# Routing of two expert layers rebuilt: how tokens are counted, placed and compared with their slots

**Profile.** One profiled execution on the slowest core, in us unless ns is written; L12 is line 12 of the kernel. 1 busy time (PEld: TensorE's weight loads), 2 busy tenths in 40 slices (PEclk: granted clock), 3 DMA queues, 4 the chain that ended last, 5 costly groups with the idle time before them and its releaser, 6 DMA issues. The chain is left out here.

```text
span 1510.4 us, 23738 instructions
## 1 busy us (share of the span) xinstructions
PE 1233.4 (82%) x7901; PEld 975.6 (65%) x7901; DVE 1104.8 (73%) x1857; ACT 931.0 (62%) x1143; POOL 463.0 (31%) x502
## 2 busy tenths in 40 slices
PE   5999997469999994459999995489965389999991
PEld 5899997369999994324343442323324379999991
DVE  6557778559889885616759897456787679989984
ACT  4556554146666663279999972599931056666662
POOL 1030000034455442202321522245330045455444
PEclk9999998569999997679999997689985589999996
DMA  8500001247777773203333330168721357777755
GB/s 310 220 1 1 2 1 45 88 142 246 244 235 249 245 231 126 75 28 140 139 140 139 139 161 6 56 224 287 278 100 56 119 160 252 249 229 250 250 162 177
DMA packets 114600, 234.21 MB, mean 155 GB/s; under 512 B 15192, under 2 KB 86256, under 8 KB 104048
## 3 DMA queue, kind: packets, MB, share of 16 engines
q1 hardware_dynamic: 104816, 208.51, 40.6%
q0 software_dynamic: 8832, 24.13, 4.8%
q10 hardware_dynamic: 896, 0.86, 0.2%
HBM read 179.40 MB, written 54.07 MB: 155 GB/s over the span
## 5 line engine op out<-in xcount | busy, mean ns | idle before, releaser
L1070 ACT ACTIVATE hid_x<-ps_hx,b_sb 128x256 f32<-128x256 f32 x368 | 154.2, 472 | 176.7 <-PE ps_hx L932 176.7
L930 PE MATMUL ps_hx<-rows_hi_x,w_hi_x 128*128 128x256 f32 x736 | 205.7, 279 | 2.8 <-DVE rows_lo_x L1095 2.8
L1445 POOL COPY near<-xn 128x64 f32<-128x64 f32 (+1 forms) x128 | 118.4, 935 | 291.5 <-PE ps_att_enc L1475 171.9
L930 PE MATMUL ps_yx<-w_hi_x,hid_hi_x 128*128 128x256 f32 x736 | 207.5, 282 | 0.0
L932 PE MATMUL ps_hx<-rows_hi_x,w_lo_x 128*128 128x256 f32 x736 | 205.3, 279 | 0.0
L931 PE MATMUL ps_hx<-rows_lo_x,w_hi_x 128*128 128x256 f32 x736 | 205.2, 279 | 0.0
L931 PE MATMUL ps_yx<-w_lo_x,hid_hi_x 128*128 128x256 f32 x736 | 203.8, 277 | 0.0
L932 PE MATMUL ps_yx<-w_hi_x,hid_lo_x 128*128 128x256 f32 x736 | 203.6, 277 | 0.0
L1545 DVE TENSOR_TENSOR edge<-edge,adjT 128x2048 f32<-128x2048 f32 x64 | 147.4, 2322 | 56.7 <-ACT edge L1413 56.6
L1407 ACT ACTIVATE edge<-f,f_half 128x2048 f32 x96 | 185.9, 1987 | 0.0
L1413 ACT ACTIVATE edge<-edge 128x4096 f32<-128x4096 f32 x48 | 172.5, 3601 | 0.0
(11 more groups left out here) (290 smaller groups left out, 2806.4 us busy)
## 6 DMA issues: line engine op xcount, KB each, us to landing
kept_dram<-x SPq DMA_DIRECT2D x32, 1024.0 KB, 3.9
x<-kept_dram SPq DMA_DIRECT2D x32, 1024.0 KB, 4.9
xn<-in_L_ffn_w SPq DMA_DIRECT2D x23, 1024.0 KB, 5.8
xnT<-in_L_ffn_w SPq DMA_DIRECT2D x23, 1024.0 KB, 7.1
xn<-in_L_ffn_W SPq DMA_DIRECT2D x23, 1024.0 KB, 5.5
xnT<-in_L_ffn_W SPq DMA_DIRECT2D x23, 1024.0 KB, 7.2
adj_rows<-in_adj SPq DMA_DIRECT2D x16, 1024.0 KB, 5.4
got_c<-results SPq DMA_DIRECT2D x16, 512.0 KB, 7.9
```

What stands on the lines that cost most here:

```text
L930: nc.tensor.matmul(out, w_hi, x_hi, start=start, stop=False)
L1070: nc.scalar.activation(hid[:, m, :], ps_h[:, m, :], ACT.Relu, bias=b1_sb[:, u, m:m + 1]).then_inc(hid_full, 1)
L1445: nc.gpsimd.tensor_copy(g.near[:, j % g.NEAR, 0:DH], k.xn[:, j, ds((hp * 2 + q) * DH, DH)]).then_inc(near_ready, 1)
```

**Starting point.**

| what | value |
|---|---|
| median of three runs | 1514.29 us (1512.07 to 1514.64) |
| the profiled execution's own time | 1512.46 us |
| its span | 1510.4 us |
| PE, DVE, ACT, POOL busy | 82%, 73%, 62%, 31% |
| mean granted clock of TensorE | 0.896 |
| layer 1, 1159.0 to 1179.3 us (transposes, logits) | PE busy 20.10 of 20.30 us, DVE 4.65, clock 0.50 |
| layer 1, 1179.3 to 1192.4 us (choice, counts, experts of the blocks) | DVE busy 11.19 of 13.10 us, PE 1.22, clock 0.50 |
| four transposes (128x128 f32) in that clock | 1.09 us |
| product of the tile comparison with the lane numbers (128x1472 bf16, DVE L888) | 0.60 us in layer 0, 3.09 us in layer 1 |
| the same with the tile numbers (POOL L910, layer 1) | 2.65 us |
| bf16 matmuls of slots (L788), 64 records | 5.6 us |

**Task.**

```python
# x: 2048 x 256 after layer norm; gate_w: 256 x 8
probs = jax.nn.softmax(x @ gate_w + gate_b, axis=-1)
top_v, top_i = jax.lax.top_k(probs, 2)
# layer 0: shares = softmax(top_v); layer 1: shares = top_v / top_v.sum()
for e in range(8):
    ce = jnp.sum(jnp.where(top_i == e, shares, 0.0), axis=-1)
    h = jax.nn.relu(x @ w1[e] + b1[e])          # 256 -> 1024
    out = out + ce[..., None] * (h @ w2[e] + b2[e])   # 1024 -> 256
```

**Change tried.** The gate's weights, padded to 32 columns, are now the stationary operand: eight matmuls move 512 tokens each, write rows of logits into four groups of 32 partitions, and ScalarE's copy and four transposes bring them back to tokens. All transposes of the input use four buffers. The choice is made from the logits; the shares are computed from the difference of the two largest, beside the counting. The counts over tiles are summed in PSUM by 16 matmuls with a matrix of ones in bf16, and the expert of each block is computed on GpSimd. The comparison with 128 lanes is made in 32 steps on VectorE, each with its matmul behind it, and both tile products are made on VectorE. Constants for this are made at the end of the first phase's GpSimd program. Below are the new lines and their surroundings; removed lines are in the listing above.

```diff
+GE = 32
...
+            (k.gate_w[:, 0, :, 0:E], I["L0_ffn_gate_w"].rearrange("(c p) e -> p c e", p=P)),
+            (k.gate_w[:, 1, :, 0:E], I["L1_ffn_Wg"].rearrange("(c p) e -> p c e", p=P)),
...
+                g.tensor_scalar(k.tile_at[:], k.iota[:, 0:ST], -float(P), None, ALU.mult).then_inc(consts, 1)
+                g.tensor_scalar(k.block_at[:], k.iota[:, 0:NB], float(BLK), None, ALU.mult).then_inc(consts, 1)
+                g.tensor_copy(k.ones_b[:], k.ones[:]).then_inc(consts, 1)
+                g.affine_select(out=k.before_b[:], in_=k.ones[:], compare_op=ALU.is_gt, fill=0.0, base=0,
+                                pattern=[[1, P]], channel_multiplier=-1).then_inc(consts, 1)
+                g.affine_select(out=k.below[:], in_=k.below[:], compare_op=ALU.is_gt, fill=0.0, base=0,
+                                pattern=[[1, E], [-1, E]], channel_multiplier=0).then_inc(consts, 1)
...
+    NX = 4
...
             def _(pe):
...
+                t = nc.tensor
+                def turn(q):
+                    pe.wait_ge(tile_ready, 2 * q + 2)
+                    if q >= NX:
+                        pe.wait_ge(pair_sb, q - NX + 1)
+                    for c in range(KC):
+                        for u in range(2):
+                            ins = t.transpose(ps_xn[:, q % NX, c * 2 * P + u * P:c * 2 * P + (u + 1) * P],
+                                              k.xn[:, 2 * q + u, c * P:(c + 1) * P], k.ident[:])
+                    ins.then_inc(pair_ps, 1)
+                def logits(half):
+                    pe.wait_ge(pair_sb, 4 * half + 4)
+                    for c in range(KC):
+                        for u in (2 * half, 2 * half + 1):
+                            ins = t.matmul(ps_l[u * GE:(u + 1) * GE, :], k.gate_w[:, layer, c, :], k.xnT[:, c, u * 512:(u + 1) * 512],
+                                           start=(c == 0), stop=(c == KC - 1))
                     return ins
...
+                for q in range(4):
+                    turn(q)
+                logits(0)
+                for q in range(4, 8):
+                    turn(q)
+                logits(1).then_inc(row_ps, 1)
+                pe.wait_ge(row_sb, 1)
+                for u in range(4):
+                    ins = t.transpose(ps_t[:, u * P:(u + 1) * P], logit_rows[:, u * P:(u + 1) * P], k.ident[:])
+                ins.then_inc(logit_ps, 1)
+                pe.wait_ge(zeroed, 1)
                 pe.wait_ge(hot_ready, 1)
...
+                t.matmul(ps_c[:, 0:(NT + 1) * E], k.before_b[:], flat(both[:]), start=True, stop=False)
+                for n in range(NT):
+                    ins = t.matmul(ps_c[:, (n + 1) * E:(NT + 1) * E], k.ones_b[:], both[:, n:n + 1, :].to_broadcast([P, NT - n, E]),
+                                   start=False, stop=(n == NT - 1))
+                ins.then_inc(count_ps, 1)
+                pe.wait_ge(tile_hot_ready, 2)
                 for c in range(TOP):
...
                     for n in range(NT):
...
+                        pe.wait_ge(lane_ready, c * NT + n + 1)
+                        ins = t.matmul(ps_i[:, 0:2 * ST], lane_hot[:, c, n, :], tile_hot[:, c, n].rearrange("p h t -> p (h t)"),
+                                       start=(c == 0 and n == 0), stop=(c == TOP - 1 and n == NT - 1))
                 ins.then_inc(holder_ps, 1)
             @block.scalar
             def _(act):
...
+                s = nc.scalar
                 layer_norm_sqrt(k, act, var_ready, std_ready)
...
+                for q in range(NT // 2):
+                    act.wait_ge(pair_ps, q + 1)
+                    s.activation(k.xnT[:, :, q * 2 * P:(q + 1) * 2 * P],
+                                 ps_xn[:, q % NX, :].rearrange("p (c t) -> p c t", c=KC), ACT.Copy).then_inc(pair_sb, 1)
+                act.wait_ge(row_ps, 1)
+                s.activation(logit_rows[:], ps_l[:], ACT.Copy).then_inc(row_sb, 1)
                 act.wait_ge(shifted, 1)
...
+                s.activation(ratio[:], ratio[:], ACT.Exp).then_inc(exped, 1)
                 if layer == 0:
...
+                    act.wait_ge(shifted, 2)
+                    s.activation(flat(prob[:]), flat(prob[:]), ACT.Exp).then_inc(exped, 1)
+                    act.wait_ge(shifted, 3)
+                    s.activation(ratio[:], ratio[:], ACT.Exp).then_inc(exped, 1)
             @block.vector
             def _(dve):
...
                 layer_norm_vector(k, dve, Chain(dve, ln_done), var_ready, std_ready, tile_ready, stats_taken=True)
                 chain = Chain(dve, dve_done)
                 link = chain.link
+                over_e = lambda t: t.rearrange("p (n o) -> p n o", o=1).to_broadcast([P, NT, E])
+                def shares():
+                    link(v.tensor_scalar(total_p[:], ratio[:], 1.0, None, ALU.add))
+                    link(v.reciprocal(k.pair_w[:, :, 0], total_p[:]))
+                    chain.did(v.tensor_tensor(k.pair_w[:, :, 1], ratio[:], k.pair_w[:, :, 0], ALU.mult))
                 dve.wait_ge(logit_ps, 1)
...
+                link(v.tensor_tensor(logit[:].rearrange("p (q u) e -> p q u e", u=4),
+                                     ps_t[:].rearrange("p (u q e) -> p q u e", u=4, e=GE)[:, :, :, 0:E],
+                                     k.gate_b[:, layer, :].rearrange("p (o w e) -> p o w e", o=1, w=1).to_broadcast([P, 4, 4, E]), ALU.add))
                 for n in range(NT):
...
+                    chain.did(v.max(top[:, n, :], logit[:, n, :]))
                 chain.settle()
+                v.tensor_tensor(ratio[:], top[:, :, 1], top[:, :, 0], ALU.subtract).then_inc(shifted, 1)
+                if layer == 0:
+                    v.tensor_tensor(prob[:], logit[:], top[:, :, 0:1].to_broadcast([P, NT, E]), ALU.subtract).then_inc(shifted, 1)
                 for n in range(NT):
...
+                    chain.did(v.max_index(top_i[:, n, :], top[:, n, :], logit[:, n, :]))
                 chain.settle()
                 link(v.tensor_copy(pick[:], top_i[:, :, 0:TOP]))
                 for c in range(TOP):
                     chain.did(v.tensor_tensor(hot[:, c], pick[:, :, c:c + 1].to_broadcast([P, NT, E]),
                                               k.iota[:, 0:E].rearrange("p (o e) -> p o e", o=1).to_broadcast([P, NT, E]), ALU.is_equal))
                 chain.settle()
...
+                v.tensor_tensor(both[:, 0:NT, :], hot[:, 0], hot[:, 1], ALU.add).then_inc(hot_ready, 1)
+                dve.wait_ge(exped, 1)
                 if layer == 0:
...
+                    dve.wait_ge(exped, 2)
+                    link(v.tensor_reduce(total_p[:], prob[:], AX_X, ALU.add))
+                    link(v.reciprocal(total_p[:], total_p[:]))
+                    v.scalar_tensor_tensor(out=ratio[:], in0=ratio[:], scalar=-1.0, in1=total_p[:], op0=ALU.add, op1=ALU.mult).then_inc(shifted, 1)
                 else:
...
+                    shares()
                 dve.wait_ge(count_ps, 1)
...
+                link(v.tensor_tensor(cmp8[:], ps_c[:, NT * E:(NT + 1) * E].rearrange("p (e o) -> p e o", o=1).to_broadcast([P, E, E]),
+                                     k.block_at[:, 0:E].rearrange("p (o b) -> p o b", o=1).to_broadcast([P, E, E]), ALU.is_gt))
                 link(v.tensor_reduce(blocks[:], cmp8[:], AX_X, ALU.add))
...
+                link(v.tensor_tensor(before8[:], k.below[:].rearrange("p (e f) -> p e f", f=E),
+                                     blocks[:].rearrange("p (o f) -> p o f", o=1).to_broadcast([P, E, E]), ALU.mult))
+                v.tensor_reduce(begin[:], before8[:], AX_X, ALU.add).then_inc(ends_ready, 1)
+                dve.wait_ge(ends_ready, 1)
+                link(v.scalar_tensor_tensor(out=base[:], in0=ps_c[:, 0:NT * E].rearrange("p (n e) -> p n e", e=E), scalar=-(P - 1) / 2.0,
+                                            in1=begin[:].rearrange("p (o e) -> p o e", o=1).to_broadcast([P, NT, E]), op0=ALU.add, op1=ALU.add))
                 for c in range(TOP):
...
+                    chain.did(v.tensor_tensor(slot_e[:, c], hot[:, c], base[:], ALU.mult))
                 chain.settle()
+                link(v.tensor_reduce(slot_f[:].rearrange("p c n -> p (c n)"), slot_e[:].rearrange("p c n e -> p (c n) e"), AX_X, ALU.add))
+                link(v.tensor_scalar(tile_m[:], slot_f[:], 1.0 / P, float(3 * 2 ** 22), ALU.mult, ALU.add))
+                link(v.tensor_scalar(tile_b[:], tile_m[:], -float(3 * 2 ** 22), -float(P), ALU.add, ALU.mult))
+                chain.did(v.scalar_tensor_tensor(out=place[:], in0=slot_f[:], scalar=(P - 1) / 2.0, in1=tile_b[:], op0=ALU.add, op1=ALU.add))
+                link(v.tensor_tensor(at_tile[:], tile_b[:].rearrange("p c (n o) -> p c n o", o=1).to_broadcast([P, TOP, NT, ST]),
+                                     k.tile_at[:].rearrange("p (c n t) -> p c n t", c=1, n=1).to_broadcast([P, TOP, NT, ST]), ALU.is_equal))
+                dve.wait_ge(ids_ready, 1)
```

(91 more changed lines are left out.)

88 lines of the change are left out of this document (19 added, 69 removed).

**After the run.** Run time went down by 1.6%.

The kernel after takes 1488.8 us (median; 1485.55 to 1489.88) where the kernel before took 1513.18 us beside it: a ratio of 0.9838, 95% interval 0.9821 to 0.9856. The profiled execution took 1485.55 us, with a span of 1483.8 us and a mean granted clock of 0.911 (before 0.896).

What follows compares the result with a forecast made beforehand. The prediction took each expert layer's routing as a serial stretch bounding the kernel. Savings of 3 + 1.9 - 1 + 5.5 + 3.2 + 0.6 = 13.2 us a layer, 26 in both, less 2 given back: 1490 us, range 1482 to 1500.

Steps and rivals of the forecast that it cites:

- the front of the routing: Layer norm's scaling to the read of the logits, PE at half clock: 17 us in place of 20, 3 saved a layer.
- The eight matmuls overlapped in pairs: In the routing's front: fp32 matmuls of 512 columns, cold and overlapped in pairs, take about 7 us.
- The choice: Right after the bias the largest is taken, skipping maximum, exponential and division: 1.9 us saved a layer.
- the additions over tiles: From the counts to the tile comparison, about eleven steps (3.0 us) remain of 8.5 us: 5.5 saved a layer.
- the last chain: The slots' last chain of operations, at the end of the routing, gets 0.6 us shorter a layer.
- The counting matmuls: Seventeen bf16 matmuls for the counts, against two fp32, cost about 1 us more a layer.
- what the slots' chain loses, the kernel loses: Routing taken as serial: no expert work starts before token_of is written, so its savings count in full, in both layers.
- What was to be given back: 2 us in all, for row gathers that now run while the expert weights are still coming in.
- The lane comparison in 32 steps: Tile comparison's end to the slots' last chain: steps of 0.11 us each, 3.5 us together; 3.2 saved a layer.
- A slower kernel: 1524 us, chance 0.03: wide matmuls serial at half clock, lane steps of 0.29 us, gathers waiting 8 us behind weights.

**Why the time was forecast rightly, and which steps of it were not.**

**The outcome and its main cause.** The kernel became 24 us faster, 1488.8 us in place of 1513.2. The main cause is the front of the routing, up to the read of the logits: 20.9 us in each layer before, 13.1 after. With the old front put back alone the kernel took 1507.2 us, so it is worth 18 of the 24 us. In that kernel's trace the two routings grew by 18.8 us, 15.7 of it the fronts and the rest a longer wait at the phase's end. Most of what the front gained is TensorE's clock, 1.00 in place of 0.50 for the larger part of it. The forecast was 1490 us, but two of its terms were wrong by 9.6 and 7.4 us, in opposite directions.

**The front was forecast to save 3 us a layer and saved 7.8.** The step that failed took the new instructions at half clock, as the old ones had run. The clock is what came out otherwise: 0.50 from end to end with the old instructions; with the new, 0.50 in the first sixteen transposes and 1.00 in everything behind them. At half clock the new front would take 18.7 us, an estimate: 13.1, and 1.7 for each of its two groups of four matmuls (1.91 us in the full clock, 3.63 in another execution where the clock had not risen yet), 1.7 for sixteen transposes (1.97 and 3.68) and 0.45 for the last four (0.66 and 1.11). So 2.2 us of the 7.8 are less work, near the forecast, and 5.6 are the clock. That is a term mis-sized by 4.8 us a layer, since the level of the clock in it was wrong.

A run bears this out from the other side. With the old front put back and four matmuls, whose result nothing reads, ahead of it to raise the clock, the same old instructions took 17.8 and 17.9 us in place of 20.9, and the kernel 1500.2 us in place of 1507.2. The clock fell back to 0.50 within that front; a pair of tiles took 1.28 us before the fall and 2.45 behind it.

What in the new front raises the clock stays open: in layer 0 it rose ahead of the first wide matmul, with only the transposes behind it, and no run changed the order of the transposes alone. The 7.8 us are those of the fastest of the four executions. In six of ten profiled layers with this front the clock rose later, and the front took 14.8 to 15.3 us, so the usual gain is nearer to 6.

**The eight matmuls overlapped in pairs, as forecast.** Four of them took 1.91 us in the full clock, 0.48 each, where the full-width fp32 matmuls of 512 columns of this kernel take 0.87. The Trainium skill, "TensorE: Matmul & The Clock Gate", section "Why this matters for your kernels", says that matmuls with small outputs run concurrently when each output lies at its own group of 32 PSUM partitions. The trace agrees for the order used here, in which neighbours change between two such groups.

**The choice, the additions over tiles and the last chain** were priced rightly, in the trace: 1.9, 5.6 and 0.6 us saved for 1.9, 5.5 and 0.6. The counting matmuls were forecast to cost 1 us more and cost 0.1 in layer 1 and 0.2 in layer 0.

**But the 5.6 us bring nothing that can be told in this kernel.** With the additions over tiles and the blocks' experts put back on VectorE the kernel took 1489.6 us, the same within the noise, where 11 us more were due if the saving were on the path. This is a second step that failed: the forecast took it that what the slots' chain loses, the kernel loses, as if nothing else ended with it. A second chain starts at the counts: blocks' experts, SyncE's load issues, end of the phase. The change made its first part longer, 6.8 us from the counts to the experts on GpSimd against 4.9 on VectorE. In layer 1 SyncE then issues eight loads, the last of them done 9.55 us behind the experts (1169.77 to 1179.32), while the slots are ready at 1176.16. The experts' phase starts at 1179.74. Before, the slots came last.

**What was to be given back was forecast as 2 us in all and was 9.4:** 3.1 and 3.3 us of waiting for SyncE's last issue, which the forecast did not have, and 2.65 and 0.35 us by which the first gathers got slower, which it had. With the second block's loads moved behind the end of the phase, the phase ended 0.3 us behind the slots, but the gathers took 8.3 and 10.0 us, and the kernel 1485.5. With these loads held back until the first rows were there the kernel took 1479.3 us, 9.5 less than the kernel with the change as it stands, with gathers of 5.0 us in layer 1 and 6.0 in layer 0 in place of 7.6 and 9.5. The two runs show both causes: the issues of the loads for the wait, their traffic for the gathers. The surplus of the front (9.6 us in both layers) and this loss (7.4 over the forecast) nearly cancel. That the total came out is luck.

**The lane comparison in 32 steps** was forecast at 0.11 us a step and took 0.165 (5.28 / 32), so the stretch around it saved 2.1 us and not 3.2. Against two large operations without GpSimd beside them (4.54 us) the steps are not faster at all; the slots come 0.3 to 0.4 us earlier, which fits the matmuls that follow each step. What they do save is GpSimd's wait: with the two large operations put back GpSimd's last operation on the blocks' experts took 2.21 us in place of 0.36, and the kernel 1495.1 us, 6.3 more. By the traces 2.5 of these 6.3 us lie in the two routings; where the rest lies is open.

**A slower kernel** was feared if the wide matmuls ran one after another in the half clock, if each step took 0.29 us, and if the gathers came 8 us late. None of the three was so large: even in the half clock four matmuls took 3.63 us, where one after another they would take about 7 (an estimate, twice 0.87 us each), the steps took 0.165 us each, and the gathers came 2.65 us late at most.

**What to carry to other kernels.**

Price a chain at both levels of TensorE's clock when its instructions change, and read the granted clock of that very stretch, not of the whole kernel: here the clock was 5.6 of 7.8 us. Where a phase ends for all engines at once, list every chain that ends there, the engine that issues the loads among them; shortening one brings only what the next one leaves, here 5.6 us a layer of work and no gain that can be told. Loads that nobody needs yet should wait until the small transfers on the path have landed: moving one block's loads behind the first rows gave 9.5 us.

**What the runs showed that was not expected.**

- TensorE's clock fell from 1.00 to 0.50 while it was busy without a gap, with the old front in a clock raised beforehand: 1.00 in the stretch from 1159 to 1161 us, 0.51 in the next 2 us, with the same transposes and matmuls of 8 columns in both, and then 2.45 us for a pair of tiles in place of 1.28. With the new front the rise came at varying moments: the front took 13.1 us in four of the ten profiled layers that had it, and 14.8 to 15.3 in the others, with the same instructions; in the slower ones the first group of matmuls still took 3.63 us in place of 1.91. In the fast ones the clock was up as that group began.
- An operation of GpSimd on 128x23 elements took 2.21 us beside a large DVE operation with two inputs, and 0.36 beside the small steps of one input each. The Trainium skill, "SBUF — State Buffer", section "Who interferes with whom", says that a DVE instruction with two SBUF inputs contends with a GpSimd instruction that reads SBUF, and calls the port pair that they share an exclusive lock. The trace agrees: GpSimd's operation, which began 0.26 us behind DVE's first, ended at 1176.12 us, 0.2 us behind the end of the first of DVE's two, taking that as half of their 4.54 us from 1173.65 on.
- SyncE's issue of the last of eight weight loads took 3.92 us in layer 1 and 4.41 in layer 0, where the others took 0.35 to 0.44; where the first block's four were issued alone in the routing, none took over 0.44. The kernel before had the same long issue (4.16 us in layer 1), but it was over 7 us before the phase's end.
